# Graph network kernel on eight cores: first loads on other queues, bias rows inside a weight load, batch norm constants on VectorE, and new orders of the engines' queues

## The chip, the cores and the metric

The kernel runs on all 8 cores of one Trainium2 chip. Each core computes 4 of the 32 graphs of the batch with the same program and its own data; the cores don't exchange anything. The time is device microseconds of the slowest core.

## The reference

`x` is (32, 256, 128), `adj` a 0/1 matrix (32, 256, 256). Cut to what matters:

```python
h = relu(layernorm(x))
# first layer, per graph (n = 256 nodes, d = 128)
xc = h.T
c1 = relu(bn1(conv1(xc)))                      # 1x1 convolution
x_conv = relu(bn2(conv2(c1)) + xc).T           # 17 taps along the nodes
s = h @ w_se.T + b_se                          # 3 columns
A = exp(-dist(s, s)) * adj
x_nmp = A @ relu(h @ w_msg.T + b_msg)
gi = concat(x_conv, x_nmp) @ w_ih.T + b_ih;  gh = h @ w_hh.T + b_hh
r, z = sigmoid(gi_r + gh_r), sigmoid(gi_z + gh_z)
x1 = x + (1 - z) * tanh(gi_n + r * gh_n) + z * h
# second layer
h2 = relu(layernorm(x1)); Xp = h2 @ W_a; S = Xp @ Xp.T
S = leaky_relu(S / (|row| * |col|), -0.2); att = softmax(where(adj > 0, S, -9e15))
out = x1 + elu(att @ h2 + bias)
```

(The layer's mask is `adj`.)

## The kernel before

All work is written out by hand as one queue of calls for each engine; a call waits for semaphores and then issues its instructions, and an engine works its queue strictly in order. Letters: `b` is one of a core's 4 graphs, `k` one of its 2 pairs of graphs, `t` one of the 2 halves of 128 nodes. Tiles have 128 partitions; activations stand with features on the partitions and 256 nodes along them (128x256).

The start. SyncE's queue issues the loads of `x_in[0]`, `mids` (message weights, embedding weights and `W_a`), the conv2 taps in four parts, `x_in[2]` and `x_in[3]`, the adjacency matrices and the gate weights; ScalarE's queue issues `x_in[1]`, `smalls` (batch norm and gate vectors, conv1 weights) and the two rows of `bias_rows`. VectorE computes the moments of graphs 0 and 1 (`moments1`, L641 and L645), GpSimd 1/sigma with an addition and a power (`rstd1_`, L366 and L369), VectorE splits the bias rows into a rounded part and a rest (`split_bias`, L658 and L661) and normalizes (`xn1_`, L651). TensorE, which multiplies the identity until then (`warm`, L968), transposes (`hT_`, L973), and ScalarE takes the positive part (`h_cols`, L211). Then follow `conv1` (L979), `messages` (a product of the bias parts with rows of ones, L986, and the product with the weights, L989) and conv2 (L1020).

The 17 taps are computed as sums and differences of even and odd columns (`conv2_common`, `conv2_odd`, `conv2_even`), and every product as three products of rounded parts and rests (HH, HL, LH), since TensorE reads float32r there. The weights are split on the chip for that: `tap_sums` (L668, L670), `sums_rounded`, `sums_rest`, `odd_...`, `even_...` and `gate_...`, spread over VectorE and ScalarE. The batch norm constants `bn_s` and `bn_b` that `c1_cols` and `c1_hi` need come from five small GpSimd instructions (`norm_consts`, L385 to L393), one of them a power.

The middle. Distances (`lrT_`, `dist`), message passing (`nmp`), the gates (`gate_...`, L962 to L964) and the second pair's conv2 share TensorE; `reset`, `update`, `candidate_tanh` (ScalarE) and `gated`, `candidate`, `keep_`, `state_share`, `new_state` (VectorE) make the new state; `gruT_` (L1101) transposes it and `residual1` and `moments2` give `x1` and its moments; GpSimd gives 1/sigma again.

The end. For each graph: `xn2_`, `h2T_` (L1107), `h2_cols`, `xp` (L1112), `xp_cols`, `scores` (L1116), `row_norms` (L507) and `leaky` (L512) on ScalarE, the reciprocal norms on GpSimd and TensorE (`imag_`, `imag_row_`, L1122), `scaled` (L777) and `masked` (L784) on VectorE, `prob_` (L517, ScalarE), `probT_` (L1129), `probT_cols`, `pv` (L1137), `u_exp_` (L523), `u_neg_`, `elu_`, `result`, and the store by SyncE (L342). The `BANK_...` tuples say which of the eight PSUM banks each product uses.

What the first calls of VectorE's queue wait for:

```python
def split_bias():
    dve.wait_ge(bias_loaded, 16)
    for row in (0, Q):
        last = dve.tensor_copy(bias_parts[row:row + 1, :], bias_rows[row:row + 1, :])
...
moments1(0)
moments1(1)
split_bias()
xn1_(0)
```

Of the kernel before, what the change touches and what calls it, by code (L numbers as in the profile page):

```python
# [37 lines left out]
W_MSG, W_A, NMID = 0, SE_EVEN, SE_EVEN + D  # L38


BANK_HT = (0, 1, 4, 7)
BANK_CONV1 = (0, 1, 5, 7)
BANK_MSG = (2, 3, 6, 4)
BANK_SIDES = (4, 7)
BANK_DIST = (4, 4, 7, 4)
BANK_NMP = (6, 3, 5, 0)
BANK_COMMON = (1, 2)
BANK_CONV2 = (0, 1)
BANK_R = (1, 3, 5, 0)
BANK_ZI = (7, 5, 3, 2)  # L50
BANK_GRU = (0, 5, 0, 5)
BANK_H2T = (5, 3, 1, 3)
BANK_XP = (5, 3, 1, 3)
BANK_SCORE = (5, 2, 3, 0, 1, 0, 3, 4)
BANK_IMAG = (5, 5, 1, 7)
BANK_PROB = (2, 5, 7, 4, 2, 7, 1, 3)
BANK_PV = (2, 5, 3, 4, 2, 7, 1, 3)

def build(nc, x, adj, adj_t, small, mid, bias_in, att_in, w_taps0, w_taps1, w_taps2, w_taps3, w_gates, out):
# [1307 lines left out]
```

## Time and profile before

| | us |
|---|---|
| median of 3 runs | 78.83 (78.22 to 79.81) |
| the profiled execution | 79.06 |
| its span, slowest core (core 1) | 77.2 |
| span of the eight cores | 74.5 to 77.2 |
| busy on core 1: TensorE, VectorE, ScalarE, GpSimd | 67.7, 58.8, 45.2, 15.1 |

The span runs from the first to the last instruction of one core; the 1.9 us between it and the execution's time lie outside the instructions. The profile is of one execution; busy times come from the hardware's records, and the ends of matmuls are modelled.

### The profile page before, as it was taken

What the parts mean: (1) busy time and instruction counts of PE and PEld (TensorE: products, weight loads), DVE (VectorE), ACT (ScalarE), POOL (GpSimd) and SP (SyncE); (2) the same over time, 40 slices, a digit from 0 to 9 for tenths busy, and PEclk for the clock granted to TensorE, in tenths of its full rate; (3) what the DMA queues carried; (4) which work ended last, traced back from release to release, by engine and by line L of the source; (5) the groups of instructions that cost most, each with busy time, mean ns of one, the idle gap of its engine ahead of it and who ended that gap; (6) DMA issues with size and microseconds to landing.
All of it is one profiled execution on the core that took longest, in us unless ns stands there. A gap on an engine that the chain in (4) does not pass through costs nothing.

```text
span 77.2 us, 1598 instructions; the slowest of 8 cores (74.5 to 77.2 us)
## 1 busy us (share of the span) xinstructions
PE 67.7 (88%) x458; PEld 60.2 (78%) x458; DVE 58.8 (76%) x216; ACT 45.2 (59%) x129; POOL 15.1 (20%) x55
## 2 busy tenths in 40 slices
PE   2993499999999999999999999999999798879900
PEld 2992475999988789999998899999966378669700
DVE  3152980999999679945389299699899898999980
ACT  0600148990479951824388733056589799999810
POOL 5468500033500000000000006004007543210000
PEclk9999758999999999999999999999999999999999
DMA  0957999996000000000000000000000000000052
GB/s 1 257 82 222 329 332 306 314 298 239 19 0 0 0 0 0 4 8 0 0 0 0 0 0 8 0 0 0 0 0 4 0 0 0 0 0 8 30 173 69
DMA packets 2892, 5.22 MB, mean 68 GB/s; under 512 B 322, under 2 KB 1732, under 8 KB 2884
## 3 DMA queue, kind: packets, MB, share of 16 engines
q1 hardware_dynamic: 2592, 4.92, 21.8%
q10 hardware_dynamic: 292, 0.20, 0.9%
q14 instruction: 4, 0.03, 0.4%
q8 instruction: 4, 0.07, 0.4%
HBM read 4.60 MB, written 0.52 MB: 66 GB/s over the span
## 4 chain that ended last, share of the span: by engine, by line
PE 71%; ACT 11%; DMA 7%; DVE 4%; issue 2%; ACTq 1%; DVEq 0%
PE bank L1020 25%; DMA bias_rows<-bias_dram 7%; PE bank L964 6%; PE bank L963 6%; PE bank L962 5%; PE bank L1013 4%; ACT edge L517 3%; PE bank L989 3%; PE bank L1112 3%; PE bank L979 3%; PE bank L1116 3%; ACT xn L523 3%; PE bank L1005 2%; PE bank L973 2%; ACT adjT L507 2%
## 5 line engine op out<-in xcount | busy, mean ns | idle before, releaser
L373 POOL TENSOR_TENSOR var<-mv,eps 128x2 f32<-128x2 f32 x4 | 1.3, 328 | 35.7 <-DVE mv L757 35.7
L968 PE MATMUL bank<-ident 128*128 128x128 f32 x34 | 6.8, 368 | 1.5 <-POOL ident L407 1.5
L968 PEld LDWEIGHTS bank<-ident 128*128 128x128 f32 x34 | 6.3, 280 | 1.5 <-POOL ident L407 1.5
L211 ACT ACTIVATE hT<-bank 128x256 f32<-128x256 f32 x4 | 1.5, 382 | 9.2 <-PE bank L973 9.2
L1020 PE MATMUL bank<-cv_hi,c_wl 128*128 128x256 f32 x34 | 5.5, 295 | 0.0
L1020 PE MATMUL bank<-cv_hi,c_wh 128*128 128x256 f32 x34 | 5.4, 290 | 0.0
L1020 PE MATMUL bank<-cv_lo,c_wh 128*128 128x256 f32 x34 | 5.2, 290 | 0.0
L1137 PE MATMUL bank<-r_t,raw 128*128 128x128 f32 x32 | 4.9, 287 | 0.1
L1020 PEld LDWEIGHTS bank<-cv_hi,c_wl 128*128 128x128 f32 x34 | 4.6, 189 | 0.3
L1020 PEld LDWEIGHTS bank<-cv_hi,c_wh 128*128 128x128 f32 x34 | 4.6, 189 | 0.1
L1137 PEld LDWEIGHTS bank<-r_t,raw 128*128 128x128 f32 x32 | 4.3, 190 | 0.5 <-ACT raw L208 0.3
L1116 PE MATMUL bank<-z_t 128*128 128x256 f32 x16 | 4.2, 386 | 0.5 <-ACT z_t L208 0.5
L1020 PEld LDWEIGHTS bank<-cv_lo,c_wh 128*128 128x128 f32 x34 | 4.4, 189 | 0.1
L473 ACT ACTIVATE n_hi<-bank 128x256 fp32r<-128x256 f32 x4 | 1.5, 385 | 4.8 <-PE bank L1013 4.8
L517 ACT ACTIVATE edge<-edge,rmin 128x256 f32<-128x256 f32 x8 | 4.1, 521 | 0.0
L1013 PE MATMUL bank<-edge,msg 128*128 128x256 f32 x16 | 4.1, 379 | 0.0
L973 PE MATMUL bank<-ident,xn 128*128 128x128 f32 x8 | 2.1, 353 | 2.3 <-DVE xn L651 2.3
L777 DVE SCALAR_TENSOR_TENSOR edge<-bank,imag,edge 128x256 f32<-128x256 f32 x8 | 3.7, 480 | 0.4 <-PE bank L1122 0.4
L1020 PE MATMUL bank<-cv_hi,c_sh 128*128 128x256 f32 x18 | 3.9, 309 | 0.0
L962 PE MATMUL bank<-h_hi,g_wh 128*128 128x256 f32 x12 | 3.8, 318 | 0.0
L258 DVE TENSOR_TENSOR edge<-edge,adjT 128x512 f32<-128x512 f32 x4 | 2.7, 681 | 1.4 <-ACT edge L469 1.4
L1116 PEld LDWEIGHTS bank<-z_t 128*128 128x128 f32 x16 | 2.7, 190 | 1.2 <-ACT z_t L208 0.9
(153 smaller groups left out, 224.9 us busy)
## 6 DMA issues: line engine op xcount, KB each, us to landing
adjT<-adj_t_dram SPq DMA_DIRECT2D x2, 512.0 KB, 9.9
adj_in<-adj_dram SPq DMA_DIRECT2D x2, 512.0 KB, 12.2
raw<-w_taps_dram SPq DMA_DIRECT2D x3, 256.0 KB, 6.7
g_w<-w_gates_dram SPq DMA_DIRECT2D x1, 576.0 KB, 10.2
out_dram<-msg SPq DMA_DIRECT2D x4, 128.0 KB, 1.7
x_in<-x_dram SPq DMA_DIRECT2D x3, 128.0 KB, 7.1
raw<-w_taps_dram SPq DMA_DIRECT2D x1, 320.0 KB, 6.4
mids<-mid_dram SPq DMA_DIRECT2D x1, 130.0 KB, 3.0
```

The source lines that it names most:

```text
L258: eng.tensor_tensor(edge[b][:, :, :], edge[b][:, :, :], adjT[k][:, g * NT:(g + 1) * NT, :], ALU.mult).then_inc(edge_done[b], 1)
L517: act.activation(att[b][:, t, :], att[b][:, t, :], ACT.Exp, scale=-1.0, bias=rmin[b][:, t:t + 1], accum_out=rsum[b][:, t:t + 1]).then_inc( ...
L777: dve.scalar_tensor_tensor(att[b][:, t, :], ps_cols(BANK_IMAG[b]), imag[b][:, t:t + 1], att[b][:, t, :], ALU.mult, ALU.mult).then_inc(an_d ...
L962: pe.matmul(out, w_hi, v_hi, start=start, stop=False, skip_group_check=shared)
L963: pe.matmul(out, w_hi, v_lo, start=False, stop=False, skip_group_check=shared)
L964: return pe.matmul(out, w_lo, v_hi, start=False, stop=stop, skip_group_check=shared)
L968: pe.matmul(bank[:, n, 0:P], ident[:, :], ident[:, :], start=True, stop=True)
L973: last = pe.transpose(bank[:, BANK_HT[b], t * P:(t + 1) * P], xn1[b][:, t, :], ident[:, :])
L1013: last = pe.matmul(ps_cols(BANK_NMP[b]), msg[b][:, m, :], edge[b][:, m, :], start=(m == 0), stop=(m == NT - 1))
L1020: last = pe.matmul(out, (w_lo if term == LH else w_hi)[:, m, :], (v_lo if term == HL else v_hi)[:, :, of], start=(start and n == 0), stop= ...
L1116: pe.matmul(ps_cols(BANK_SCORE[NT * b + t]), xpT[b][:, t * P:(t + 1) * P], xpT[b][:, :], start=True, stop=True).then_inc(score_mm, 1)
L1137: last = pe.matmul(bank[:, BANK_PV[NT * b + t], 0:D], probT[b][:, m, t * P:(t + 1) * P], h2b[b][:, m, :], start=(m == 0), stop=(m == NT - 1))
```

## The change

1. SyncE's queue begins with the first part of the taps (320 KB), then `mids`, then the other taps. `x_in[0]` goes to the head of ScalarE's queue, ahead of `x_in[1]` and `smalls`.
2. The load of `bias_rows` is gone. The two rows stand in 132 further columns of `mids` (`W_BIAS`), at partitions 0 and 32, zeros elsewhere. `split_bias` waits for `mids` and casts all 33 rows in one instruction. It comes behind `xn1_(1)` in VectorE's queue.
3. `norm_consts` moves from GpSimd to VectorE. Its power is taken together with that of graph 1's 1/sigma: `norm_vars` on VectorE, ahead of `xn1_(0)`, writes two further columns of `var1[1]`, and `rstd1_(1)` raises four columns instead of two.
4. `warm` at the start has 11 products instead of 13, and the `warm(2, 1)` between the first two transposes is gone; `conv1(0)` and `messages(0)` move ahead of `conv1(1)`.
5. New orders in the queues of all five engines, new PSUM banks for nearly all products, some operations on the other of VectorE and ScalarE, `moments2` split into `stats2` and `aggregates2`.
6. New functions (`x1_base`, `x1_share`, `x1_keep`, `centered_...`, `row_scale`, `x1_cols`, `xp_scaled`, `joint_result`, `v_pos_`, `late_constants`) that nothing calls, with `LATE` and `JOINT` empty.

The core of the diff (`-` before, `+` after):

```diff
-            load_x(0)
+            sp.dma_start(c2_w[:, LOADS[0][0]:LOADS[0][1], :], w_taps0).then_inc(taps_loaded[0], 16)
             sp.dma_start(mids[:, :], mid).then_inc(mid_loaded, 16)
-            for n, taps in enumerate((w_taps0, w_taps1, w_taps2, w_taps3)):
-                sp.dma_start(c2_w[:, LOADS[n][0]:LOADS[n][1], :], taps).then_inc(taps_loaded[n], 16)
+            sp.dma_start(c2_w[:, LOADS[1][0]:LOADS[1][1], :], w_taps1).then_inc(taps_loaded[1], 16)
...
             def rstd1_(b):
...
+                if b == NORMS_WITH:
+                    pool.wait_ge(bn_step, 1)
+                width = NT + 2 if b == NORMS_WITH else NT
+                pool.tensor_tensor(rstd1[b][:, 0:width], var1[b][:, 0:width], half[:, 0:width],
+                                   ALU.pow).then_inc(rstd1_done, 1)
...
+            act.dma_start(x_in[0][:, :, :], x[0]).then_inc(x_loaded[0], 16)
             act.dma_start(x_in[1][:, :, :], x[1]).then_inc(x_loaded[1], 16)
             act.dma_start(smalls[:, :], small).then_inc(small_loaded, 16)
-            act.dma_start(bias_rows[0:Q + 1:Q, :], bias_in.broadcast_to([2, SE_EVEN])).then_inc(bias_loaded, 16)
             h_cols(act, 0)
+            sums_rounded(act, 0)
             h_cols(act, 1)
-            h_rounded(act, 0)
+            c1_hi(0)
             c1_cols(0)
+            c1_hi(1)
             c1_cols(1)
...
+            def norm_vars():
+                dve.wait_ge(small_loaded, 16)
+                dve.tensor_scalar(var1[NORMS_WITH][:, NT:NT + 2], norm["v"], 1.0, BN_EPS,
+                                  ALU.mult, ALU.add).then_inc(bn_step, 1)
+
+            def norm_consts():
+                dve.wait_ge(rstd1_done, NORMS_WITH + 1)
+                dve.tensor_tensor(bn_s[:, :], rstd1[NORMS_WITH][:, NT:NT + 2], norm["g"], ALU.mult).then_inc(bn_step, 1)
+                dve.wait_ge(bn_step, 2)
+                dve.tensor_tensor(bn_m[:, :], bn_s[:, :], norm["m"], ALU.mult).then_inc(bn_step, 1)
+                dve.wait_ge(bn_step, 3)
+                dve.tensor_tensor(bn_b[:, :], norm["b"], bn_m[:, :], ALU.subtract).then_inc(norms_made, 1)
+
             def split_bias():
-                dve.wait_ge(bias_loaded, 16)
-                for row in (0, Q):
-                    last = dve.tensor_copy(bias_parts[row:row + 1, :], bias_rows[row:row + 1, :])
-                last.then_inc(bias_split, 1)
+                dve.wait_ge(mid_loaded, 16)
+                dve.tensor_copy(bias_parts[:, :], bias_rows).then_inc(bias_split, 1)
...
             moments1(0)
             moments1(1)
+            norm_vars()
+            xn1_(0)
+            tap_sums(0)
+            xn1_(1)
             split_bias()
-            xn1_(0)
-            xn1_(1)
-            tap_sums(0)
-            sums_rounded(dve, 0)
+            norm_consts()
+            tap_sums(1)
             sums_rest(dve, 0)
...
-            warm(13, 0)
+            warm(11, 0)
             hT_(0)
-            warm(2, 1)
+            conv1(0)
             hT_(1)
-            conv1(0)
+            messages(0)
             conv1(1)
-            messages(0)
             messages(1)
```

TensorE's queue around the last gates, after the change (batch 3's gates are the last; before, `scores(0, 0)` and all that follows it stood behind them):

```python
            xp(0)
            pe.wait_ge(r_t_done, 3)
            nmp(3)
            pe.wait_ge(gw_done, 3)
            scores(0, 0)
            scores(0, 1)
            gate_r_h(3)
            gate_z_h(3)
            h2T_(1)
            gruT_(2)
            gate_r_n(3)
            gate_in_n(3)
            gate_r_c(3)
            pe.wait_ge(leaky_done, 2)
            imag_row_(0)
            gate_in_c(3)
            gate_z_n(3)
            gate_z_c(3)
```

## Rows read from the trace of the kernel before

**Rows 1.** Cores: span and mean granted TensorE clock.

```profile
core 1: 77.2 us, clock 0.976
...
core 3: 74.7 us, clock 1.000
core 4: 75.9 us, clock 0.996
...
core 6: 77.0 us, clock 0.978
```

**Rows 2.** Timeline, core 1: start us, us, engine, line, operation, [idle before].

```profile
1.51 4.93 PE L968 MATMUL bank<-ident 128*128 128x128 f32 x26 [1.51 <-POOL ident L407]
...
3.52 0.49 DVE L641 BATCH_NORM_STATS2 stat<-x_in 128x6 f32<-128x128 f32 x2 [1.93 <-DMA x_in<-x_dram]
...
4.65 0.71 POOL L369 TENSOR_TENSOR rstd<-var,half 128x2 f32<-128x2 f32 x1
...
7.21 0.48 DVE L658 CAST bias_parts<-bias_rows 1x132 fp32r<-1x132 f32 x2 [2.27 <-DMA bias_rows<-bias_dram]
...
8.06 1.12 DVE L651 TENSOR_SCALAR xn<-x_in,mv,rstd 128x128 f32<-128x128 f32 x4
...
8.72 0.69 PE L973 MATMUL bank<-ident,xn 128*128 128x128 f32 x2 [2.28 <-DVE xn L651]
...
9.22 0.42 DVE L670 TENSOR_TENSOR c_s<-raw 128x256 f32<-128x256 f32 x1
9.45 0.38 ACT L211 ACTIVATE hT<-bank 128x256 f32<-128x256 f32 x1 [5.56 <-PE bank L973]
...
13.99 0.62 PE L1020 MATMUL bank<-cv_hi,c_sh 128*128 128x256 f32 x3
```

**Rows 3.** Timeline, core 3, the same columns.

```profile
5.89 0.52 DVE L658 CAST bias_parts<-bias_rows 1x132 fp32r<-1x132 f32 x2 [0.40 <-DMA bias_rows<-bias_dram]
...
6.76 1.12 DVE L651 TENSOR_SCALAR xn<-x_in,mv,rstd 128x128 f32<-128x128 f32 x4
...
11.43 0.61 PE L1020 MATMUL bank<-cv_hi,c_sh 128*128 128x256 f32 x3
```

**Rows 4.** Chain that ended last, core 3: start us, us, what.

```profile
9.76 0.32 PE bank L986
10.07 0.64 PE bank L989 x4
```

**Rows 5.** The same chain, core 1: what one transpose pair and one conv1 take.

```profile
23.41 0.22 PE bank L973 x2
...
24.98 0.43 PE bank L979 x2
```

**Rows 6.** Windows, core 1: us, busy of each engine, PEclk, DMA share, GB/s.

```profile
4.00:5.00 1.00, 1.00 (x7) 1.00 (x6) 0.88 (x7) 0.00 (x0) 0.54 (x2) 1.00 0.31 15
8.65:12.06 3.41, 3.34 (x12) 2.60 (x12) 2.55 (x9) 1.55 (x4) 0.32 (x2) 0.50 0.99 324
14.00:56.00 42.00, 42.00 (x320) 39.64 (x319) 34.26 (x111) 24.01 (x58) 4.48 (x8) 1.00 0.12 37
56.00:72.90 16.90, 15.04 (x94) 11.62 (x93) 15.95 (x71) 15.91 (x62) 4.69 (x8) 1.00 0.01 1
```

**Rows 7.** DMA issues of core 1: KB each, median us to landing.

```profile
raw<-w_taps_dram SPq DMA_DIRECT2D x1, 320.0 KB, 6.4
...
x_in<-x_dram ACTq DMA_DIRECT2D x1, 128.0 KB, 3.0
smalls<-small_dram ACTq DMA_DIRECT2D x1, 71.0 KB, 3.2
```

**Rows 8.** Waits of core 4: us in total, times, longest.

```profile
PE bank L973 <- DVE xn L651: 1.5, 1, 1.5
```

**Rows 9.** Waits of core 6, the same columns.

```profile
PE bank L973 <- DVE xn L651: 1.9, 1, 1.9
```

**Rows 10.** Timeline, core 7.

```profile
6.32 0.19 POOL L385 TENSOR_SCALAR bn_v<-smalls 128x2 f32<-128x2 f32 x1 [0.38 <-DMA smalls<-small_dram]
```

More of the change, by code:

```diff
@@ L37, with build @@
 NSMALL = NVEC + D
[L38 to L59, printed above, removed]
+W_MSG, W_A, W_BIAS, NMID = 0, SE_EVEN, SE_EVEN + D, 2 * SE_EVEN + D
+BANK_HT = (0, 1, 2, 4)
+BANK_CONV1 = (0, 1, 0, 6)
+BANK_MSG = (2, 3, 2, 5)
+BANK_SIDES = (2, 1)
+BANK_DIST = (4, 7, 1, 7)
+BANK_NMP = (1, 3, 3, 3)
+BANK_COMMON = (0, 0)
+BANK_CONV2 = (1, 6)
+BANK_R = (7, 3, 3, 6)
+BANK_ZI = (4, 5, 2, 1)
+BANK_GRU = (4, 3, 4, 7)
+BANK_H2T = (0, 7, 0, 1)
+BANK_XP = (0, 6, 0, 1)
+BANK_SCORE = (2, 0, 6, 1, 6, 4, 1, 4)
+BANK_IMAG = (0, 7, 6, 0)
+BANK_RROW = (0, 0, 0, 0)
+BANK_PROB = (4, 4, 7, 2, 1, 7, 0, 4)
+BANK_PV = (2, 0, 7, 2, 1, 7, 0, 4)
+def build(nc, x, adj, adj_t, small, mid, att_in, w_taps0, w_taps1, w_taps2, w_taps3, w_gates, out):
     fp32 = mybir.dt.float32
@@ L820, in _ @@
             emb_(1)
             tap_sums(3)
+            c1_lo(dve, 0)
+            c1_d(dve, 0)
+            embedding(0)
             d_lo(dve, 0)
-            tap_sums(2)
             moments1(2)
+            sums_rest(dve, 2)
+            sums_rest(dve, 3)
+            moments1(3)
+            xn1_(2)
             odd_rest(dve, 0)
-            embedding(0)
-            xn1_(2)
-            moments1(3)
-            h_rest(dve, 1)
-            gate_rounded(dve, 1)
-            sums_rest(dve, 2)
@@ L1257, in _ @@
             gate_z_c(2)
+            xp(0)
+            pe.wait_ge(r_t_done, 3)
+            nmp(3)
+            pe.wait_ge(gw_done, 3)
+            scores(0, 0)
+            scores(0, 1)
+            gate_r_h(3)
             gate_z_h(3)
-            pe.wait_ge(r_t_done, 3)
-            h2T_(0)
+            h2T_(1)
+            gruT_(2)
+            gate_r_n(3)
             gate_in_n(3)
-            gate_r_h(3)
-            gate_r_n(3)
             gate_r_c(3)
+            pe.wait_ge(leaky_done, 2)
@@ L1265, in _ @@
+            imag_row_(0)
+            gate_in_c(3)
             gate_z_n(3)
-            gate_in_c(3)
             gate_z_c(3)
             pe.wait_ge(r_t_done, 4)
-            gruT_(2)
-            h2T_(1)
-            xp(0)
             xp(1)
-            scores(0, 0)
+            scores(1, 0)
             pe.wait_ge(gw_done, 4)
-            scores(0, 1)
-            scores(1, 0)
-            pe.wait_ge(leaky_done, 1)
-            gruT_(3)
             scores(1, 1)
             h2T_(2)
+            probT_(0, 0)
@@ L1281, in _ @@
+            warm(1, 7)
+            gruT_(3)
+            xp(2)
             pe.wait_ge(x1_done, 4)
-            imag_row_(0)
-            xp(2)
+            imag_row_(1)
+            probT_(0, 1)
+            pv(0, 0)
+            pe.wait_ge(leaky_done, 3)
             scores(2, 0)
+            pe.wait_ge(probT_done[1], 1)
+            scores(2, 1)
             pe.wait_ge(leaky_done, 4)
-            scores(2, 1)
-            pe.wait_ge(an_done, 2)
-            imag_row_(1)
+            warm(3, 1)
```

584 lines of the change are left out of this document (332 added, 252 removed).

## The prediction

> **What bounds the kernel now.** I read the spans of the cores first, because the metric is the slowest core. They differ by 2.5 us [rows 1]: cores 1 and 6 need about 77 us at a granted clock of 0.98, core 3 needs 74.7 us at 1.000. All run the same program, so the difference is an experiment that the profile has already made. The timeline of the first 14 us shows where it arises. On core 1 VectorE has the moments of the first two inputs at 4.9 us and GpSimd has the first 1/sigma at 4.65 + 0.71 = 5.36 us, but VectorE, an in-order engine, stands at `split_bias` (L658) for 2.27 us until the small bias transfer lands at 7.2 us; `xn1_(0)` (L651), the work TensorE waits for, starts at 8.06 us, and the conv2 stream (L1020) at 13.99 us [rows 2]. On core 3 the same bias lands at 5.9 us, `xn1_(0)` starts at 6.76 and conv2 at 11.43 us [rows 3]. From conv2's start to the end both need the same: 77.2 - 13.99 = 63.2 and 74.7 - 11.43 = 63.3 us. So everything behind conv2's start is one rigid piece, and what comes ahead of it is paid one for one.
>
> The step from `xn1_(0)` to conv2 is 5.93 us on core 1 and 4.67 on core 3. The extra 1.26 us is TensorE's clock: on core 1 it stood idle for 2.28 us ahead of the first transposes, and its granted clock was then 0.50 (1.2 instead of 2.4 GHz) from 8.65 to 12.06 us [rows 2, 6]. Core 6, idle 1.9 us, has the low mean clock too; core 4, idle 1.5 us, shows 0.996 [rows 1, 8, 9]. An idle stretch somewhere between 1.5 and 1.9 us ahead of the start costs this kernel 1.3 us.
>
> The windows show the rigid piece [rows 6]. From 14 to 56 us TensorE is busy without a gap (42.00 of 42.00 us; VectorE 34.26, ScalarE 24.01): an order changes nothing there unless it makes TensorE wait. From 56 to 72.9 us VectorE (15.95) and ScalarE (15.91 of 16.9) are both full and TensorE has 15.04.
>
> **The front, part by part.**
> The bias load goes, and `split_bias` moves behind `xn1_(0)`, `tap_sums(0)` and `xn1_(1)`. That takes the stall of 2.27 us and the split itself (7.21 to 8.06, 0.85 us) off the path of `xn1_(0)`. What is late next is 1/sigma: on core 1 `xn1_(0)` could start at about 5.4 instead of 8.06 us [rows 2].
>
> In its place `xn1_(0)` meets two things. First, x0 comes first on ScalarE's queue, where x1 was and needed 3.0 us from an issue at 0.73, landing at 3.7; it was awaited until 3.52 us before [rows 2, 7]. That is 0.2 us at least; a gain is excluded, as x0 doesn't stand nearer to a queue's head than before. Beside it SyncE's queue now sends 320 KB of taps instead of the 128 KB of x0. In the trace of before, the DMA throughput fell to 15 GB/s between 4 and 5 us, when those taps came into the engines, and the bias, on the other queue, landed only afterwards [rows 6]. If that stall belongs to the taps, it now lies over x0 and x1. Bounds: 0.2 us, and about 1.7 us (7.2 - 5.5, by which the bias was later than a small transfer without the stall, taken from the smalls' 3.2 us after issue, would have been). I take 0.6.
> Second, `norm_vars`, queued ahead of `xn1_(0)`, waits for `smalls`, now third on ScalarE's queue behind 256 KB. Third there was the bias (issued at 1.65 us, landed 5.9 to 7.2); as second, smalls needed 3.2 us, on core 7 it was awaited until 6.32 [rows 2, 3, 7, 10]. So 4.9 to 7.2 us; queued behind it are both `xn1_`, the shared power of `rstd1_(1)` and all of TensorE. I take 6.3 us for the slowest of eight cores, nearer to core 7's row, which is the same transfer. With `norm_vars` itself `xn1_(0)` starts at T = 6.4 us; bounds 5.6 and 7.35.
>
> The Trainium skill, "DMA: Bandwidth & Descriptors", section "Issuing engines are not separate DMA queues", says that transfers issued by different engines run on the same 16 DMA engines and interleave, and that several issuers only save issue time. By it the move of x0 to another queue buys nothing by itself, which is the sign of the term above; had I counted both queues as independent, T would be 5.6.
>
> From T to conv2, at full clock: `xn1_(0)` 0.6; `hT_(0)` 0.45; `h_cols(0)` 0.38 with its hops, so `conv1(0)` at T + 1.6. VectorE does `tap_sums(0)` (0.65 with its copy) and `xn1_(1)`, done at T + 1.75; `hT_(1)` follows `conv1(0)` at T + 2.05 and the bias is split at T + 2.3 (one cast for both rows). Then TensorE is back to back: `messages(0)` 0.32 + 0.64, `conv1(1)` 0.43, `messages(1)` 0.96 [rows 4, 5]: conv2 at T + 4.65. ScalarE's `c1_hi(0)`, `c1_cols(0)`, `c1_hi(1)` behind the three norm constants (VectorE to T + 2.95) end at T + 4.4, hidden under `messages(1)`. So this step is core 3's 4.67 again; the moved constants (five GpSimd steps before, one of them a power of some 0.7 us) cost nothing while messages cover them, 0.3 us if not. `mids`, second behind the 320 KB, is needed at T + 1.75 = 8.15 us; even if it took what the first taps took (1.15 + 6.4 = 7.6 us) it stays hidden [rows 7]. The first taps themselves are needed at 7.0 us and are now issued 0.9 us earlier; all later loads of SyncE's queue stand behind the same bytes as before. ScalarE, which issues x0 more and the bias less, has no work before the first `h_cols`.
>
> The warm-up is two matmuls shorter: 26 records took 4.93 us [rows 2], so 22 end at 5.7 to 6.0 instead of 6.44 us. With T = 6.4, TensorE idles about 1.1 us before `hT_(0)` at 7.06 and 0.5 us before `conv1(0)`. The largest is below core 4's 1.5 us, the sum about at it; I take the clock as kept.
>
> Conv2 starts at 6.4 + 4.65 = 11.05 us, against 13.99 on the slowest core: -2.95 us (-1.25 of it clock).
>
> **The new orders.** I walked the first 14 us of TensorE's conv2 queue against VectorE's and ScalarE's queues with the durations of before. VectorE reaches `conv2_cols(0)` some 12 us behind conv2's start, TensorE needs it at 14: no gap. Nearer to its deadline is the load of the gate weights: behind the same bytes as before its landing stays, while its use moves up by the 2.95 us. In 14 to 56 us the engines' work is the same, and covered by TensorE's full queue. For the end, `xp(0)`, `scores(0, .)`, `h2T_(1)`, `gruT_(2)` and an `imag_row_` now stand ahead of the last gates: 0.43 + 0.86 + 3 x 0.22 = 1.95 us that delay batch 3 [rows 5], in exchange for five ScalarE passes and five VectorE passes of some 0.4 us, about 2 us each, taken out of a stretch in which both are full [rows 2, 6]. That cancels. Moves between VectorE and ScalarE (messages, a probT, casts) give VectorE about 1 us less in all. I take 62.8 instead of 63.2 us, between 61.8 (half of the 1.9 us in which TensorE is idle before 72.9 us regained, and some drain) and 65.1 (the 1.95 us paid and nothing back).
>
> Sum for the slowest core: 11.05 + 62.8 = 73.85 us. The profiled execution took 79.06 us around a span of 77.2, so 1.86 us lie outside: 75.7. It was 0.23 us above the median of 78.83, so 75.5 against the median.
>
> **Rivals.**
> A. Inputs early and an order that fits: T = 5.6, body 61.8, giving 72.05 us and a time of 73.7. For it: on core 1 smalls needed no more than 3.2 us [rows 7]; against it: the maximum of eight cores decides.
> B. The wait moves to `norm_vars`. Smalls land where the bias did, 7.2 us; T = 7.35; TensorE idles from 5.9 to 8.0 us, 2.1 us, more than core 6, so the clock falls and the step takes 5.93: conv2 at 13.3, span 76.1, time 77.7. For it speaks that the bias was third on the same queue [rows 2, 3]. Without the fall it is 76.4. A rule of the Trainium skill would bring B about: "DMA: Bandwidth & Descriptors", section "Back-pressure in remote DMA", says that stalled writes stall an engine's other queues too; the trace's late bias agrees, though these are loads from HBM.
> C. Slower. TensorE's queue now holds `h2T_(0)`, `xp(0)` and two scores ahead of batch 3's gates, and each waits on a chain through VectorE, GpSimd (0.7 us a power) and ScalarE. If `xn2_(0)` or `xp_cols(0)` is late, TensorE stands inside its full stretch and everything moves one for one. It outweighs the front from 3.35 us of such waits on; with 5 us the time is 80.5. Against it: in the trace of before TensorE found nothing to wait for in that stretch, with chains of the same lengths [rows 6].
> D. The change doesn't remove the wait, `split_bias` now standing for `mids`: excluded down to 0.5 us by the bound above; it goes into B.
>
> **How the numbers follow.** Forecast (74.7 to 76.6): 0.47; A: 0.17; B with its milder form: 0.25; C: 0.11. A measurement of this kernel tells about 2%, 1.6 us, from no change, so faster means below 77.25 us: the forecast, A and half of B, 0.75; within: the other half of B and a little of C, 0.17; slower: 0.08. The range takes in A's 73.7 and B's 77.7: 73.7 to 77.9.
>
> **What would show it.** Right: no VectorE wait at `split_bias`; `xn1_(0)` at 5.6 to 7.0 us on all cores and its wait ended by smalls or 1/sigma; conv2 4.6 to 4.8 us later; a clock of 1.00 over the first 15 us on nearly all cores; cores within 1.5 us of each other; TensorE without gaps for some 42 us. Wrong: a low-clock stretch at 8 to 12 us; a VectorE wait on `x_in` or `smalls` past 7 us; waits of TensorE on L702, L763 or L208 inside the full stretch, or a body beyond 64 us.

## The result

The changed kernel is slower: 83.24 us median (82.88 to 83.72, four runs) against 79.32 us for the kernel before on the same chip (78.22 to 80.26, four runs), a ratio of 1.063 with the interval [1.050, 1.077]. Predicted were 75.5 us and a range of 73.7 to 77.9. The profiled execution took 82.97 us around a span of 81.2, so 1.8 us lie outside, about as before. A ratio compares executions in which neither die ran slower than the other, so where too few of those were left only the median is given; the profiled execution of the changed kernel is not one of them, but the others took as long (82.9 to 83.9 us).

The cores of the changed kernel, first: span and mean granted TensorE clock, as in [rows 1].

```profile
core 3: 78.9 us, clock 0.977
...
core 7: 81.2 us, clock 0.931
```

Now no core has the full clock. The slowest is core 7; its timeline follows, with the columns of [rows 2]. L661 is the moments, L679 `norm_vars`, L671 `xn1_`, L383 the power on GpSimd, L1039 the warm-up, L1044 `hT_`, L1050 `conv1`, L1091 conv2.

```profile
1.51 4.43 PE L1039 MATMUL bank<-ident 128*128 128x128 f32 x22 [1.51 <-POOL ident L417]
...
5.54 0.49 DVE L661 BATCH_NORM_STATS2 stat<-x_in 128x6 f32<-128x128 f32 x2 [4.09 <-DMA x_in<-x_dram]
...
6.66 0.71 POOL L383 TENSOR_TENSOR rstd<-var,half 128x2 f32<-128x2 f32 x1
6.88 0.48 DVE L661 BATCH_NORM_STATS2 stat<-x_in 128x6 f32<-128x128 f32 x2 [0.57 <-DMA x_in<-x_dram]
...
8.80 0.17 DVE L679 TENSOR_SCALAR var<-smalls 128x2 f32<-128x2 f32 x1 [1.16 <-DMA smalls<-small_dram]
8.88 0.60 DVE L671 TENSOR_SCALAR xn<-x_in,mv,rstd 128x128 f32<-128x128 f32 x2
...
9.14 1.01 POOL L383 TENSOR_TENSOR rstd<-var,half 128x4 f32<-128x4 f32 x1 [1.23 <-DVE var L679]
...
9.53 0.69 PE L1044 MATMUL bank<-ident,xn 128*128 128x128 f32 x2 [3.60 <-DVE xn L671]
...
10.79 1.19 PE L1050 MATMUL bank<-hT,smalls 128*128 128x256 f32 x2 [0.56 <-ACT hT L221]
...
16.28 0.99 PE L1091 MATMUL bank<-cv_hi,c_sh 128*128 128x256 f32 x3
```

Read the brackets from the top. VectorE waits for x0 to 5.54 us (before: 3.52), then for x1 to 6.88, then for smalls to 8.80. A longer wait for x0 and two new ones, for x1 and for smalls, have taken the place of the one for the bias, and `xn1_(0)` starts at 8.88 us, 0.8 later than on the slowest core before. TensorE, whose warm-up ended at 5.94, idles for 3.60 us, and the clock falls. The loads that VectorE waits for stand in the list of DMA issues (KB each, median us to landing), which answers to [rows 7]:

```profile
raw<-w_taps_dram SPq DMA_DIRECT2D x1, 320.0 KB, 4.6
x_in<-x_dram ACTq DMA_DIRECT2D x2, 128.0 KB, 5.2
...
mids<-mid_dram SPq DMA_DIRECT2D x1, 196.0 KB, 5.4
smalls<-small_dram ACTq DMA_DIRECT2D x1, 71.0 KB, 7.1
```

The first taps gain (4.6 instead of 6.4 us); an input takes 5.2 us (the median of x0 and x1) instead of 3.0, and smalls 7.1 instead of 3.2. The windows of core 7, with the columns of [rows 6]:

```profile
9.53:16.28 6.75, 6.18 (x19) 4.08 (x19) 3.78 (x15) 3.28 (x8) 1.50 (x5) 0.50 1.00 311
16.28:58.28 42.00, 42.00 (x304) 39.43 (x304) 33.70 (x109) 24.48 (x61) 5.21 (x8) 0.97 0.07 21
58.28:75.20 16.92, 15.54 (x103) 12.56 (x102) 15.40 (x63) 14.89 (x55) 4.85 (x8) 1.00 0.01 1
```

From the first transposes to conv2 the clock is at 0.50, and the start of conv2 too (0.97 over 42 us). So the 4.0 us between the slowest cores' spans (81.2 - 77.2) are 0.8 of a later `xn1_(0)`, 1.5 of a longer step from `xn1_(0)` to conv2 (7.40 against 5.93 us) and 1.7 of a longer body, which is all that follows conv2's start (64.9 against 63.2).

### The profile page after: what moved, and what is told of

It reads as the page before. It is cut to its first block, busy times and chain, and to the rows that moved or that the text cites. A ratio compares the mean times of both kernels' runs of the same rounds, so it can differ in the third digit from the quotient of the medians.

```text
span 81.2 us, 1599 instructions; the slowest of 8 cores (78.9 to 81.2 us)
## 1 busy us (share of the span) xinstructions
PE 70.5 (87%) x458; PEld 62.2 (77%) x458; DVE 59.3 (73%) x217; ACT 46.2 (57%) x130; POOL 15.1 (19%) x50
## 3 DMA queue, kind: packets, MB, share of 16 engines
HBM read 4.66 MB, written 0.52 MB: 64 GB/s over the span
## 4 chain that ended last, share of the span: by engine, by line
PE 72%; DVE 11%; DMA 9%; issue 2%; ACT 1%; ACTq 1%; DVEq 0%
PE bank L1091 24%; DMA smalls<-small_dram 9%; PE bank L1033 6%; PE bank L1035 5%; PE bank L1034 5%; PE bank L1084 4%; PE bank L1060 4%; PE bank L1050 4%; PE bank L1231 4%; DVE xn L859 2%; DVE edge L833 2%; PE bank L1076 2%; PE bank L1057 2%; PE bank L1044 2%; PE bank L1227 2%; DVE msg L303 2%
## 5 line engine op out<-in xcount | busy, mean ns | idle before, releaser
L1039 PE MATMUL bank<-ident 128*128 128x128 f32 x34 | 6.5, 351 | 1.7 <-POOL ident L417 1.5
L1039 PEld LDWEIGHTS bank<-ident 128*128 128x128 f32 x34 | 6.0, 261 | 2.0 <-POOL ident L417 1.5
L1091 PE MATMUL bank<-cv_hi,c_wh 128*128 128x256 f32 x34 | 5.7, 292 | 0.0
L1091 PE MATMUL bank<-cv_hi,c_wl 128*128 128x256 f32 x34 | 5.4, 293 | 0.0
L661 DVE BATCH_NORM_STATS2 stat<-x_in 128x6 f32<-128x128 f32 x8 | 1.9, 284 | 4.7 <-DMA x_in<-x_dram 4.7
L1091 PE MATMUL bank<-cv_lo,c_wh 128*128 128x256 f32 x34 | 5.3, 285 | 0.0
L1044 PE MATMUL bank<-ident,xn 128*128 128x128 f32 x8 | 2.1, 353 | 3.6 <-DVE xn L671 3.6
L394 POOL TENSOR_TENSOR imag<-mag,half 128x2 f32<-128x2 f32 x4 | 3.1, 767 | 11.4 <-ACT adjT L520 11.4
L1091 PEld LDWEIGHTS bank<-cv_hi,c_wh 128*128 128x128 f32 x34 | 4.7, 190 | 0.1
L1091 PEld LDWEIGHTS bank<-cv_hi,c_wl 128*128 128x128 f32 x34 | 4.6, 189 | 0.1
L1091 PEld LDWEIGHTS bank<-cv_lo,c_wh 128*128 128x128 f32 x34 | 4.6, 189 | 0.0
L221 ACT ACTIVATE c<-bank 128x256 f32<-128x256 f32 x4 | 1.5, 383 | 5.3 <-PE bank L1222 5.3
L1044 PEld LDWEIGHTS bank<-ident,xn 128*128 128x128 f32 x8 | 1.2, 177 | 4.1 <-DVE xn L671 3.8
L1091 PE MATMUL bank<-cv_hi,c_sh 128*128 128x256 f32 x18 | 4.3, 343 | 0.0
```

Source lines behind the costliest of these rows:

```text
L1039: pe.matmul(bank[:, n, 0:P], ident[:, :], ident[:, :], start=True, stop=True)
L1044: last = pe.transpose(bank[:, BANK_HT[b], t * P:(t + 1) * P], xn1[b][:, t, :], ident[:, :])
L1091: last = pe.matmul(out, (w_lo if term == LH else w_hi)[:, m, :], (v_lo if term == HL else v_hi)[:, :, of], start=(start and n == 0), stop= ...
```

## The experiments

Beside them the kernel before took 77.4 to 78.4 us in the median. "Low" counts the cores whose mean granted clock was below 0.98, over all executions; in the changed kernel they are 35 of 40, in the kernel before, as it ran beside the experiments, 32 of 640. Experiment 5 shows that the count can miss a core. T is the start of `xn1_(0)`.

**1. The load order alone,** in the kernel before:

```diff
-load_x(0)
+sp.dma_start(c2_w[:, LOADS[0][0]:LOADS[0][1], :], w_taps0)
 sp.dma_start(mids[:, :], mid)
...
+act.dma_start(x_in[0][:, :, :], x[0])
 act.dma_start(x_in[1][:, :, :], x[1])
```

> The kernel before with one part of the change alone: the first taps at the head of SyncE's queue and x_in[0] at the head of ScalarE's, ahead of x_in[1], smalls and the bias rows; nothing else. Theory L: moments of x_in[1] end at about 7.5 us, the bias lands at 8 to 9.5 us, xn1_(0) starts at 9 to 10.5 us, TensorE idles 2.7 us and more on every core, all cores show a low clock, the time is 82 to 84 us. Rival O: within 1 us of the kernel before.

Measured: 82.49 us median (81.39 to 83.97), low 33 of 40, T at 8.0 to 9.8 us. The timeline of core 7, with a span of 79.5 us:

```profile
5.52 0.49 DVE L642 BATCH_NORM_STATS2 stat<-x_in 128x6 f32<-128x128 f32 x2 [3.93 <-DMA x_in<-x_dram]
7.32 0.49 DVE L642 BATCH_NORM_STATS2 stat<-x_in 128x6 f32<-128x128 f32 x2 [1.03 <-DMA x_in<-x_dram]
```

The same two waits, in a kernel that has nothing else of the change. The bias rows, now fourth on ScalarE's queue, are waited for as well on some cores (on core 1 to 8.99 us, T 9.83). This edit alone costs as much as the whole change.

A long idle stretch of TensorE didn't always bring the clock down. Core 5 stood idle for 3.08 us in this execution and then ran at full speed (mean clock 0.999, four products of `messages` in 0.71 us, step to conv2 4.66 us), while core 3 fell behind 2.43 us:

```profile
9.26 0.44 PE L974 MATMUL bank<-ident,xn 128*128 128x128 f32 x2 [3.08 <-DVE xn L652]
...
12.81 0.71 PE L990 MATMUL bank<-mids,hT 128*128 128x131 f32 x4
```

**2. The early bias rows alone:** in the kernel before, the bias rows among `mids`, no bias load, and

```diff
-split_bias()
 xn1_(0)
 xn1_(1)
+split_bias()
 tap_sums(0)
```

> The kernel before with the other part alone: bias rows among the message weights, their load gone, split_bias behind xn1_(1) in VectorE's queue; loads, orders, banks and norm constants otherwise as before. If the stall at split_bias was what the recorded prediction said it was: xn1_(0) starts at 5.4 to 6.3 us on all cores, TensorE idles under 0.7 us, no low clock, conv2 at 10.1 to 11 us, span 73.5 to 74.3, time 75.3 to 76.2 us. Rival (the wait only moves on, to mids with its 66 KB more, or to the norm constants on GpSimd): conv2 not before 11.5 us, time 77 us or more.

Measured: 76.27 us (76.20 to 76.43), ratio 0.990 [0.987, 0.993], low 0 of 40, T 5.1 to 5.9, conv2 at 10.2 to 11.2, spans 73.5 to 74.3. Its core 1:

```profile
5.71 0.60 DVE L650 TENSOR_SCALAR xn<-x_in,mv,rstd 128x128 f32<-128x128 f32 x2 [0.45 <-POOL rstd L369]
...
7.22 0.39 PE L969 MATMUL bank<-ident,xn 128*128 128x128 f32 x2
...
11.18 0.61 PE L1016 MATMUL bank<-cv_hi,c_sh 128*128 128x256 f32 x3
```

1/sigma is what is late next, as forecast, and the transposes on this core don't wait. This is the good half of the change.

**3. The two together,** without smalls, orders or constants (experiment 2 with the diff of experiment 1):

> The kernel before with the bias rows among the message weights and split_bias behind xn1_(1) (76.3 us), and now the new load order. It waits neither for the bias nor for smalls ahead of xn1_. So T, the start of xn1_(0), shows what the load order does to x0 and x1 alone. Theory (the inputs themselves come late behind the first taps): moments of x1 at 6.2 to 7.7 us, xn1_(0) at 7.0 to 8.0 us instead of 5.1 to 5.9, TensorE idle for 1 to 2 us ahead of the transposes, the clock low on some cores, spans 75.5 to 78, time 77.7 to 79.5. Rival (only smalls, third on ScalarE's queue, is late, and x0 and x1 would have been in time): xn1_(0) at 5.5 to 6.2 us, spans 73.9 to 74.6, time 76.3 to 76.7.

Measured: 79.95 us (78.74 to 81.32), 1.022 [1.003, 1.041], low 10 of 32, T 7.3 to 8.2 us, body 63.1 to 63.2. x1 alone, awaited to 7.52 us on core 0, makes T:

```profile
4.17 0.49 DVE L641 BATCH_NORM_STATS2 stat<-x_in 128x6 f32<-128x128 f32 x2 [2.72 <-DMA x_in<-x_dram]
7.52 0.49 DVE L641 BATCH_NORM_STATS2 stat<-x_in 128x6 f32<-128x128 f32 x2 [2.58 <-DMA x_in<-x_dram]
8.20 0.57 DVE L651 TENSOR_SCALAR xn<-x_in,mv,rstd 128x128 f32<-128x128 f32 x2
8.83 0.48 PE L970 MATMUL bank<-ident,xn 128*128 128x128 f32 x2 [2.17 <-DVE xn L651]
```

**4. Is it smalls?** The changed kernel with `xn1_(0)` ahead of `norm_vars()`:

> The changed kernel with norm_vars behind xn1_(0) in VectorE's queue, nothing else. Theory (smalls, landed at 7.6 to 8.8 us, holds the start only by some tenths, since x1 is awaited to 6.9 to 7.7 us first): xn1_(0) at 7.7 to 8.5 instead of 8.35 to 9.2 us, xn1_(1) unchanged, TensorE still idle for over 2 us, the clock falls on all cores, conv2 at 14.3 to 16.3, time 82.3 to 83.3. Rival (norm_vars' wait is what costs the start): xn1_(0) by 7.2 us, clock kept on most cores, conv2 by 12.5 us, time 79 to 80.

Measured: 82.74 us (81.96 to 83.44), 1.068 [1.052, 1.084], low 29 of 32, T 7.4 to 8.2. Smalls cost 0.7 to 1 us of T, but no time that can be told: the clock falls either way, and the power for graph 1's 1/sigma, shared with `norm_vars`, still waits for smalls, so conv2 starts at 14.9 to 15.6 us against 14.8 to 16.3 in the changed kernel.

**5. Long packets or an early issue?** A packet of the first taps has 2560 bytes (320 KB over 128 partitions), one of an input 1024. I thought that the two queues take turns packet by packet, and cut the first taps by columns, first in the changed kernel:

```diff
-sp.dma_start(c2_w[:, 0:5, :], w_taps0)
+sp.dma_start(c2_w[:, 0:2, :], w_taps0[:, 0:2, :])
+sp.dma_start(c2_w[:, 2:4, :], w_taps0[:, 2:4, :])
+sp.dma_start(c2_w[:, 4:5, :], w_taps0[:, 4:5, :])
```

> The changed kernel with its first load (the first taps, 2560 bytes a partition) in three DMAs of 1024, 1024 and 512 bytes a partition; the bytes and their place in the queue are the same. Theory (the engines serve the two queues packet by packet, so that the queue with the longer packets gets the larger share): x0 and x1 land 0.5 to 1.5 us earlier than in the changed kernel (moments of x0 at 3.8 to 4.8 instead of 4.6 to 5.9 us, of x1 at 5.8 to 6.8), smalls 0.3 to 1 us earlier, time 81 to 82.5. Rival (the share doesn't hang on the packets' size): moments and times as in the changed kernel within 0.3 us, or later by the two added issues, time 83 to 84.

Measured: 81.90 us (81.61 to 83.04), 1.065 [1.047, 1.084], low 20 of 32; moments of x0 at 3.5 to 4.3 us, of x1 at 4.6 to 5.9, T 6.2 to 7.9. The inputs are early, but TensorE's matmuls still slow down on most cores. They do so on core 4 too (span 79.8 us), whose clock is recorded as 1.00 all through the step to conv2: its four products of `messages` take 1.24 us, as long as on core 2 of experiment 7 with a recorded 0.50, and 0.71 us on core 0 (span 75.5). So the record can miss a fall, and "low" is a lower bound. Core 4, its window with the columns of [rows 6], then core 0:

```profile
11.25 1.24 PE L1062 MATMUL bank<-mids,hT 128*128 128x131 f32 x4
7.94:14.68 6.74, 6.17 (x18) 4.08 (x19) 3.74 (x15) 3.28 (x8) 1.36 (x5) 1.00 1.03 316
```

```profile
9.53 0.71 PE L1062 MATMUL bank<-mids,hT 128*128 128x131 f32 x4
```

Then the same cut in the kernel of experiment 3:

> The kernel before with the early bias rows and the new load order (79.2 us), and its first taps in three DMAs of 1024, 1024 and 512 bytes a partition. It waits neither for smalls nor for the bias. Theory (the queue with longer packets gets the larger share of the engines, and that is why the inputs were late): moments of x1 at 5.3 to 6.0 instead of 6.6 to 7.5 us, xn1_(0) at 6.0 to 6.8 instead of 7.3 to 8.2 us, conv2 at 11.2 to 12.2, spans 74.3 to 75.6, time 76.8 to 78. Rival (the gain seen in the changed kernel came from another source): xn1_(0) at 7.3 to 8.2 us as before, time 79 to 80.

Measured: 77.00 us (76.63 to 78.59), 0.995 [0.990, 0.999], low 1 of 88, T 5.5 to 6.4. That looked like proof, but three DMAs also issue all that follows 0.9 us later. The control keeps the issues and the long packets, by cutting the partitions (0:48, 48:96, 96:128):

> The same as e13_small_packets (the kernel before with early bias rows, the new load order, and the first taps in three DMAs), but cut by partitions (48, 48 and 32 of them) instead of by columns, so each packet keeps its 2560 bytes, while the number of issues, and so the 0.9 us by which the loads behind them are issued later, are the same. Theory (the size of the packets decides each queue's share): x1's moments at 6.3 to 7.5 us, xn1_(0) at 7.0 to 8.2 us as with one DMA, time 78.5 to 80. Rival (it was the later issue of the loads behind the first taps that helped the inputs): x1's moments at 4.3 to 5.7 us and a time of 76.7 to 77.3, as with the small packets.

Measured: 77.48 us (76.54 to 79.18), 0.995 [0.991, 0.999], low 3 of 88, T 5.5 to 6.3. Its core 0, to be held against experiment 3:

```profile
0.72 0.39 SPq L344 DMA_DIRECT2D raw<-w_taps_dram  x1
1.16 0.46 ACTq L529 DMA_DIRECT2D x_in<-x_dram  x1
1.17 0.41 SPq L345 DMA_DIRECT2D raw<-w_taps_dram  x1
...
4.52 0.49 DVE L643 BATCH_NORM_STATS2 stat<-x_in 128x6 f32<-128x128 f32 x2 [0.16 <-DMA x_in<-x_dram]
```

x1 comes 3 us earlier with packets of the old size. My theory of packets falls. What fits all these runs is how many bytes the other queue has been given by the time of the issue: ahead of x1 stand 320 KB of taps and 128 of x0 (and `mids`, issued beside it) in the changed kernel, but one piece of 120 KB and x0 here (and a second piece issued beside it). That would be a service in the order of issue over both queues. It is argued from these runs and has no experiment of its own: the three issues also put `mids` and the later taps 0.9 us back, and which of the two helped wasn't separated. Both variants stay above experiment 2 (ratios 0.995 against 0.990); on cores 0, 3 and 6 of the last one conv2 waits 0.9 to 1.2 us for ScalarE's `c1_hi`.

**6. The clock.** The changed kernel with `warm(26, 0)` for `warm(11, 0)`:

> The changed kernel with 26 instead of 11 products of the identity at the start, nothing else. They end at about 9 to 9.9 us, near the first transposes, so TensorE doesn't idle. If the low clock from about 9 us on comes from that idle time: the granted clock stays 1.00, the step from xn1_(0) to conv2 falls from 6.2 to 7.4 us to 4.7 to 5 us, and the time falls by 1.5 to 2.5 us to 81 us or a little more. Rival (the clock is low for the sparse work between 9 and 15 us too): the clock still falls and the time stays.

Measured: 80.03 us (79.97 to 80.12), 1.038 [1.034, 1.043], low 0 of 32, T 8.5 to 9.8, spans 77.4 to 78.3, body 63.9. Its slowest core, as in [rows 1]:

```profile
core 7: 78.3 us, clock 0.998
```

So the fall costs the slowest core about 2.9 us by the two profiled executions (81.2 to 78.3), or 2 us by the ratios (1.063 to 1.038); late loads and orders cost the rest.

**7. The loads put back** in the changed kernel:

> The changed kernel with one part undone: x_in[0] is again the first load of SyncE's queue, then mids, then the four parts of the taps; ScalarE's queue has x_in[1] and smalls only. Bias rows stay among the message weights, and all orders, banks and the norm constants stay as changed. Theory L (the 320 KB of taps ahead of x_in and smalls push the start back, and the idle TensorE then loses its clock): xn1_(0) starts at 5.6 to 6.7 us on all cores instead of 8.35 to 9.2, TensorE idles under 1.6 us, conv2 starts at 10.3 to 11.5 us, the span is about 75.2 and the time about 77 us. Rival O (the new orders cost the time, the loads little): the time stays above 81 us. Rival S (smalls ahead of xn1_(0) is the cost whatever the loads' order): xn1_(0) stays behind 7.3 us and conv2 behind 12.

Measured: 80.81 us median (79.98 to 82.14), low 15 of 32. In the profiled execution T is back at 5.1 to 6.3 us and seven cores start conv2 at 10.9 to 11.4 us and need 74.8 to 75.2 us: with the loads in the old order the front comes out as forecast. Core 2 needs 78.2, with the clock at half from 9.4 to 16.2 us, behind two short gaps of TensorE:

```profile
6.94 0.44 PE L1044 MATMUL bank<-ident,xn 128*128 128x128 f32 x2 [0.58 <-DVE xn L671]
7.52 0.23 DVE L701 COPY c_s<-raw 128x128 f32<-128x128 f32 x1 [0.64 <-DMA raw<-w_taps_dram]
7.94 0.67 PE L1050 MATMUL bank<-hT,smalls 128*128 128x256 f32 x2 [0.56 <-ACT hT L221]
```

The window of the low clock on core 2, with the columns of [rows 6]:

```profile
9.40:16.20 6.80, 6.80 (x28) 5.90 (x28) 4.81 (x22) 5.12 (x12) 0.00 (x0) 0.50 0.96 316
```

I had expected 77 us. The second of the three lines above is a new wait: `tap_sums(0)` stands ahead of `xn1_(1)` in the changed order and wants the first taps, which now land late again. Two variants move what waits. First, `norm_vars` behind `xn1_(0)` and `tap_sums(0)` behind `xn1_(1)`:

> The changed kernel with the load order of before, and in VectorE's queue norm_vars behind xn1_(0) and tap_sums(0) behind xn1_(1), nothing else. With the loads alone put back (the kernel before it) some cores lost TensorE's clock behind gaps of about 0.5 us, and one core of a denser variant stood 2.8 us at tap_sums(0) for the first taps, ahead of xn1_(1). Theory (the two loads awaited in the middle of the two normalizations make the gaps): xn1_(0) at 5.0 to 5.8 us, xn1_(1) close behind, no low clock, conv2 at 10.4 to 11.3 us, body 63.9, spans 74.4 to 75.2, time 77.0 to 77.6. Rival (the sparse start itself loses the clock, whatever VectorE waits for): some cores still fall, spans of 77 to 79, time 79.5 to 81.

Measured: 80.29 us median (78.41 to 87.28), low 12 of 32; in the longest execution two cores had mean clocks of 0.81 and 0.85, and it has no trace. Then `split_bias` ahead of `tap_sums(0)` as well:

> The changed kernel with the load order of before, and VectorE's start in the order xn1_(0), norm_vars, xn1_(1), split_bias, tap_sums(0), norm_consts: what waits for the first taps now stands behind everything that TensorE's start needs. Theory (with the inputs first, the first taps land at 6.2 to 8.1 us, and tap_sums(0), ahead of xn1_(1) or of split_bias, hands that wait to TensorE as a second gap behind the one of 0.56 us; that second gap is what lets the clock fall now and then): no gap but the one of 0.56 us ahead of conv1(0), no core below 0.98 of the clock, conv2 at 10.4 to 11.2 us, body 63.9, spans 74.4 to 75.1, time 76.8 to 77.3. Rival (something else in the changed kernel's front or orders lets the clock fall): some cores fall to spans of 77 to 79 in most executions, time 79 to 81, as in the two variants before.

Measured: 80.12 us (80.04 to 80.48), 1.036 [1.032, 1.039], low 9 of 32. Both missed: neither wait is the cause by itself. Filling the start with more products keeps the clock: `warm(13, 0)`, `hT_(0)`, `warm(2, 1)`, `conv1(0)`, `hT_(1)`, `warm(2, 3)`, first in the kernel with the loads put back:

> The changed kernel with the loads' order of before (as in e1) and a start of TensorE's queue with more identity products: 13 instead of 11, two between hT_(0) and conv1(0) and two between hT_(1) and messages(0). In e1 core 2 lost its clock from 9.4 to 16.2 us although TensorE had idled only 0.6 us before hT_(0). Theory F (sparse work between the first transposes and conv2 also costs the clock): no low clock on any core, spans of all cores 74.8 to 75.5 us, time 76.8 to 77.4 us against 80.8. Rival (the clock falls by chance or by something else): again one or more cores with a low clock and a time of 79 us or more.

Measured: 78.01 us (77.63 to 80.28), 1.009 [1.004, 1.013], low 1 of 88. In the profiled execution core 5 shows what `tap_sums(0)` ahead of `xn1_(1)` can cost, 2.83 us:

```profile
8.95 0.23 DVE L701 COPY c_s<-raw 128x128 f32<-128x128 f32 x1 [2.83 <-DMA raw<-w_taps_dram]
9.43 0.60 DVE L671 TENSOR_SCALAR xn<-x_in,mv,rstd 128x128 f32<-128x128 f32 x2
...
10.09 0.44 PE L1044 MATMUL bank<-ident,xn 128*128 128x128 f32 x2 [2.23 <-DVE xn L671]
```

And with that wait moved back too:

> The changed kernel with the load order of before, split_bias ahead of tap_sums(0), and the warm-up of before with warm-up matmuls after hT_(0) and hT_(1) (warm(13, 0), warm(2, 1), warm(2, 3)), all else as changed. Without these matmuls 9 of 32 cores fell below 0.98 of the clock. Theory (the sparse start is what loses the clock; with it filled, what is left of the change is its front's constants and its orders): at most 1 of 32 cores below 0.98, conv2 at 11.2 to 12.0 us, body 63.9, spans 75.1 to 75.9, time 77.3 to 77.8. Rival (the orders behind the start take part in it): some cores still fall, time 79 to 80.

Measured: 77.58 us (77.17 to 80.57), 1.004 [1.001, 1.007], low 1 of 80, conv2 at 11.0 to 11.9, body 63.8 to 64.0, spans 75.0 to 75.8. All that remains of the change here is about level with the kernel before, and 1.3 us slower than experiment 2.

**8. Which part needs the filling?** In the kernel of experiment 2, the changed start of TensorE's queue alone, then the constants on VectorE with the shared power alone, then both:

> The kernel of e5 (before, bias rows among the message weights) with part 4 of the change alone: 11 identity products instead of 13, none between the transposes, conv1(0) and messages(0) ahead. Theory F: low clock on some cores in some executions, time 77 to 81 us and scattered, against 76.3 of e5; where the clock is kept, conv2 starts as early as in e5 (10.2 to 11.2 us). Rival: the same as e5 within 0.5 us.

> The kernel of e5 with part 3 of the change alone: norm_vars on VectorE ahead of xn1_(0), the power shared with that of graph 1, the three other constants on VectorE behind split_bias. With smalls second on ScalarE's queue (landing 4.3 to 5.2 us in e5) norm_vars doesn't wait long: xn1_(0) at most 0.3 us later, conv2 within 0.3 us of e5's, time 76.0 to 76.7 us. Rival (the constants are worth something, as TensorE waits for c1_hi): conv2 0.3 us or more earlier, 75.9 us or less.

> The kernel before with the early bias rows, the batch norm constants on VectorE with the shared power, and now the changed start of TensorE's queue (warm(11, 0), hT_(0), conv1(0), hT_(1), messages(0), conv1(1), messages(1)). Each of the last two changes alone kept the clock (1 of 72 and 0 of 32 cores below 0.98); the changed kernel with its loads put back has both and lost it on 9 to 15 of 32 cores. Theory (the sparse start forgives one gap, and the shared power, which waits for norm_vars and takes 1.0 instead of 0.7 us, adds a second one ahead of hT_(1)): gaps of 0.56 and some 0.3 us, at least 4 of 32 cores below 0.98, time 78.5 to 80.5. Rival (something else in the changed front, such as the order of ScalarE's queue, makes the fall): no core below 0.98, spans 74.2 to 74.9, time 76.6 to 77.1.

Measured: the start alone 76.26 us (76.24 to 76.35), 0.986 [0.981, 0.991], low 0 of 32; the constants alone 76.94 (76.43 to 78.83), 0.993 [0.989, 0.998], low 1 of 72; both 77.31 (76.58 to 81.10), 0.997 [0.991, 1.003], low 3 of 80. My condition (4 of 32) isn't met: the pair's clock falls no more often than that of the kernel before beside it (7 of 152), and far less than in the first three kernels of experiment 7. Its two longest executions (81.0 and 81.1 us) are another matter: core 6 has 79.1 and 79.2 us at a recorded clock of 1.00, and without a trace it stays open whether that is a fall the record missed. On the one core that fell in the profiled execution a long gap stands ahead:

```profile
6.48 0.17 DVE L648 TENSOR_SCALAR var<-smalls 128x2 f32<-128x2 f32 x1 [1.72 <-DMA smalls<-small_dram]
...
7.21 0.44 PE L976 MATMUL bank<-ident,xn 128*128 128x128 f32 x2 [1.44 <-DVE xn L640]
```

`norm_vars` puts smalls on the path of `xn1_(0)` even with the old loads. A shorter warm-up, `warm(10, 0)`, in the kernel of experiment 2:

> The kernel before with the bias rows among the message weights and split_bias behind xn1_(1) (76.3 us), and the warm-up shorter: warm(10, 0) instead of warm(13, 0). There the warm-up ended after the first hT_ could have started on most cores (no idle time ahead of it). Theory (the warm-up itself is the last thing the transposes wait for): hT_(0) at T + 0.65, 0.3 to 0.8 us earlier on the cores whose warm-up ended late, conv2 at 10.1 to 10.7 us, no low clock, spans 73.1 to 73.9, time 75.7 to 76.0. Rival (the start has no slack in activity): the clock falls on some cores and the time is 77 to 78.5.

Measured: 76.67 us (75.96 to 76.87), 0.990 [0.981, 0.998], low 0 of 32: conv2 starts at 10.1 to 10.9 us, but on two cores the body took 64.4 and 64.6 us. No gain.

**9. The orders.** The kernel of experiment 6 with graph 0's scores behind the last graph's gates:

> The changed kernel with 26 identity products (as in e3, clock kept) and with scores(0, .), imag_row_(0), and the row norms, leaky and scaled of graph 0 behind graph 3's gates again, on all engines. In e3 the last update starts 44.4 us behind conv2's start (42.2 in e5) and the end comes 63.9 behind it (63.2 in e5). Theory Q (work of graph 0 put ahead of the last gates delays graph 3's chain, which ends last): the last update 1.0 to 1.3 us earlier, the body 0.3 to 0.8 us shorter, time 79.3 to 79.7 against 80.0. Rival (ScalarE and VectorE are full at the end, so the place doesn't matter or late is worse): the body as long or longer, 80.0 us or more.

Measured: 85.71 us (85.57 to 85.85), 1.108 [1.100, 1.115], low 26 of 32, TensorE waiting 1.4 us for the reciprocal norms and 0.8 us ahead of a transpose, and the granted clock at 0.50 from 62 to 68 us on core 3. I had expected 79.3 to 79.7. The new order depends on the early scores, and the time holds the fallen clock too, so this edit doesn't price them. Two rows show where the longer body arises, though not which of the new orders makes it: ScalarE's pass for `update(3)` in experiment 6 (core 5, conv2 from 14.25, span 78.2) and in experiment 2 (core 3, conv2 from 11.12, span 74.3):

```profile
58.62 0.47 ACT L505 ACTIVATE z_t<-bank,gate_b 128x256 f32<-128x256 f32 x1 [0.82 <-PE bank L1035]
```

```profile
53.30 0.48 ACT L496 ACTIVATE z_t<-bank,gate_b 128x256 f32<-128x256 f32 x1 [0.58 <-PE bank L960]
```

That is 44.4 against 42.2 us behind conv2's start, so the last gates come 2.2 us later; what follows them takes 19.6 instead of 21.0 us, 1.4 less. Net 0.8 us.

## Why the prediction was wrong

**What bounds the kernel: right.** The piece behind conv2's start is rigid (63.1 to 63.3 us on nearly all cores of experiments 1 to 3), and the bias wait cost what was said: experiment 2 moves T to 5.1 to 5.9 us.

**The step that failed first: the inputs, "I take 0.6" for x0, with bounds of 0.2 and 1.7 us, and nothing for x1.** The step noted that 320 KB would run beside x0 and asked only whether the stall near 4.5 us belonged to the taps. Against core 1 before (3.52 us) x0 was awaited 1.4 us longer in the mean of the cores and 2.3 on core 4 (to 5.86 us); it stayed within the bounds on five cores. The larger miss is that the sum had no term at all for x1, second on ScalarE's queue, whose moments stand ahead of `xn1_(0)`: awaited to between 6.9 and 7.7 us, past the forecast T of 6.4. Experiment 3 shows that x1 alone brings T to 7.3 to 8.2 us. The bound was built on how late one small transfer was, where, as far as experiment 5 shows, the bytes issued ahead count. Nor did the stall move ahead with the taps: they are issued 0.9 us earlier, and the throughput still dips at 4 to 5.5 us (experiment 2, core 3, with the old order, then core 4 of the changed kernel):

```profile
4.00:5.00 1.00, 1.00 (x7) 1.00 (x6) 0.92 (x7) 0.00 (x0) 0.50 (x2) 1.00 0.71 62
```

```profile
4.50:5.50 1.00, 1.00 (x6) 1.00 (x6) 0.00 (x0) 0.00 (x0) 0.00 (x0) 1.00 0.49 73
```

**"I take 6.3 us" for smalls, bounds 4.9 to 7.2: too early.** They landed at 8.3 to 9.1 us (6.6 to 7.4 us behind the issue at 1.65), not at 7.6 to 8.8 as the expectation of experiment 4 says, and on the slowest core they are what T waited for last. I chose core 7's row, "the same transfer", though it stood second behind 128 KB there and third behind 256 KB, beside 320 KB, here.

**"I take the clock as kept": wrong.** It hung on the two terms above; with T at 8.4 to 9.2 us TensorE idled 2.7 to 3.7 us before the transposes, and the step took 6.2 to 7.4 instead of 4.65 us. With the clock kept (experiment 6) the shortest steps measure 4.64 us, so the walk from T to conv2 was right. But the fall was also priced too low, at 1.3 us. It cost the slowest core 2.9, as the low clock lasted into conv2. Nor was an idle stretch of 1.5 to 1.9 us an edge: one core fell behind gaps of 0.58 and 0.56 us (experiment 7), another kept its clock behind 0.92 and 0.57 in the same execution, and a third kept it behind 3.08 us (experiment 1).

**"That cancels", body 62.8: wrong by its size and sign.** The last gates came 2.2 us later, where 1.95 was said to be paid; what follows them, from which passes of about 2 us on each of two engines were taken out, got 1.4 shorter. Body 63.9 at full clock, within the bound of 65.1.

**The moved constants "cost nothing":** alone, in experiment 8, they cost 0.3 us by the ratios (0.993 against 0.990 in experiment 2, whose intervals overlap), 0.7 by the medians; the shared power takes 1.01 instead of 0.71 us and waits for smalls.

**The rivals.** B was the nearest: the wait for smalls and the fall came as it described, with T 1.5 us beyond its 7.35. C was the right sign by the wrong mechanism: TensorE has no gap in its 42 us. The Trainium skill, "DMA: Bandwidth & Descriptors", section "Issuing engines are not separate DMA queues", says that transfers of different issuers share the same 16 engines and interleave. Experiment 3 agrees: x1 on ScalarE's queue pays for the bytes of SyncE's. The prediction took from it only that x0 gains nothing by its move, and not that a large load put first on one queue can delay the other queue's. The chance of 0.08 for slower came from leaving this case out.

Summed for the slowest core: forecast 73.85, measured 81.2, a miss of 7.35 us, of which T is 2.5 (8.88 against 6.4), the step 2.75 (7.40 against 4.65) and the body 2.1 (64.9 against 62.8).

Still open: why cores fall so often in the changed kernel with its loads put back (9 to 15 of 32) and seldom in experiment 8's pair (3 of 80), though both have the sparse start; and what separates a core that falls from one that doesn't behind like gaps. The best kernels found are those of experiment 2 and of the start alone in 8, at 76.3 us 1 per cent faster than the kernel before.

## What to carry to other kernels

Before a large load goes to the head of one queue, add up the bytes that are issued ahead of each awaited small load over all queues, for every load that the in-order engine waits for and not only for the first. A constant that only a later step needs shouldn't be read ahead of the first work on the critical path. Where the start of the matrix engine is short of work, count how many cores lose the clock over many executions: in experiment 7 a denser warm-up took the median from 80.1 to 77.6 us, while in experiment 8 the same sparse start cost nothing. And a run that confirms a theory by changing two things needs its control.
